# The first tile of a two-layer recommender kernel: two passes of 256 columns, or one of 512

### What is the reference?

```python
# x: (2048, 32, 64), W1: (2048, 1024), W2: (1024, 512), W3: (512, 64), Wc: (64 + 496, 1), all float32
gram = jnp.einsum('bnd,bmd->bnm', x, x)
pairs = gram[:, _IU, _JU]                       # the 496 pairs n < m
flat = x.reshape(x.shape[0], -1)
h = _batchnorm(jax.nn.relu(flat @ W1 + b1), g1, beta1)   # mean and variance over the 2048 rows
h = _batchnorm(jax.nn.relu(h @ W2 + b2), g2, beta2)
hof = h @ W3 + b3
inter = jnp.concatenate([hof, pairs], axis=1)
return inter @ Wc + bc
```

### Which lines change?

The first tile becomes one pass of 512 columns. Its x is loaded in four parts of four steps each (before: three parts, of 4, 4 and 8 steps, in each half of the rows). W1's rows and the columns of x are dealt to the steps in runs of four features and no longer one by one. There are 32 warm-up products where there were 22. `fill_c` is cut in fours of its 31 small products, which run after POOL's weight splits of steps 5 to 12; Wc is loaded after the ninth weight tile and not after all of x and the parameters. The parameters are transposed at step 13 and not between the passes, and the coefficients are built at step 12. x of the second tile is loaded in a left and a right half of its features, and its first slice alone is turned ahead of it (before: three). The tile numbers `v` fall by one.

```diff
-V_B = TILES + 1
+V_B = TILES
-WARM_UP = 22
+WARM_UP = 32
-C_AT = KT - 6
+C_AT = KT - 4
+PAR_AT = KT - 3
+FILL_FROM, FILL_BY = 5, 4
+PARTS = tuple((k, k + 4) for k in range(0, KT, 4))
+X_SP = {0: 0, 2: 1, 5: 2, 8: 3}
+X_ACT = {0: 1, 2: 2, 5: 3}
+X1_LEFT_AT, X1_RIGHT_AT = 9, 12
-PARTS = ((0, 4), (4, 8), (8, KT))
+TURNED = (2, 3, 4, 5, 7, 8, 9, 11, 12, 13, 15, KT)
...
-            return W1[P * lo:P * hi, 0:HALF].rearrange("(p t) n -> t p n", t=hi - lo)[k - lo]
+            return W1[P * lo:P * hi, 0:HALF].rearrange("(a t e) n -> t a e n", t=hi - lo, e=DK)[k - lo]
...
         # SyncE
+            for k in range(KT):
                 load_w1(0, k)
+                if k in X_SP:
+                    load_part(sp, X_SP[k], (0, 1))
+                if k == KT // 2:
+                    sp.dma_start(wc_pairs, Wc[HO:HO + NC, :].rearrange("a o -> o a").to_broadcast([P, NC])
+                                 ).then_inc(c_loaded, 16)
...
+            sp.wait_ge(w_hi, TILES)
+            load_w1(1, 0)
+            load_w1(1, 1)
+            sp.wait_ge(turned, KT // 2)
+            load_x(sp, 1, (0, 1), x_left, LEFT)
+            sp.wait_ge(turned, KT)
+            load_x(sp, 1, (0, 1), x_loaded, RIGHT)
+            load_w1(1, 2)
+            load_w1(1, 3)
...
         # POOL
             for k in range(KT):
                 lo_of_w1(0, k)
-            fill_c()
+                if k >= FILL_FROM:
+                    at = (k - FILL_FROM) * FILL_BY
+                    fill_c(range(min(at, NF - 1), min(at + FILL_BY, NF - 1)))
...
         # TensorE, in tile1
+                    if turn_constants and k == PAR_AT:
+                        pe.wait_ge(pool_set, 4)
+                        pe.wait_ge(par_loaded, 96)
+                        pe.transpose(ps_par, par_rows, ident[0:NPAR, 0:NPAR]).then_inc(par_turned, 1)
...
-            tile1(0, cols=slice(0, HB), weights=0, reuse_banks=False)
-            pe.wait_ge(pool_set, 4)
-            pe.wait_ge(par_loaded, 96)
-            pe.transpose(ps_par, par_rows, ident[0:NPAR, 0:NPAR]).then_inc(par_turned, 1)
-            tile1(1, cols=slice(HB, NT), reuse_banks=False, turn_c=True)
-            tile1(2, pairs=0, weights=1)
+            tile1(0, weights=0, reuse_banks=False, turn_constants=True)
+            tile1(1, pairs=0, weights=1)
...
         # VectorE
+            def turn_first(k):
+                lo, hi = PARTS[PART_OF[k]]
+                if k == lo:
+                    dve.wait_ge(x_part[PART_OF[k]], 64)
+                dve.transpose(turned_slot(True, k),
+                              x_raw[:, :, 32 * lo:32 * hi].rearrange("p b (a t e) -> p b a t e", t=hi - lo, e=DK)[:, :, :, k - lo, :]
+                              ).then_inc(turned, 1)
...
+            def first_tile():
+                for kk in range(TURNED[0]):
+                    turn_first(kk)
+                for k in range(KT):
+                    lo_of_x(0, k, True, first=True)
+                    if k + 1 < len(TURNED):
+                        for kk in range(TURNED[k], TURNED[k + 1]):
+                            turn_first(kk)
+                    if k == PAR_AT + 1:
+                        dve.wait_ge(par_turned, 1)
+                        dve.tensor_copy(par[:, :], ps_par).then_inc(par_ready, 1)
+                    if k == C_AT:
+                        build_c()
+                    if k == KT - 1:
+                        add_transpose_of_c()
+                dve.wait_ge(x_left, 64)
+                turn(1, 0, True)
```

More of the change, by code:

```diff
@@ L54 @@
 HB = NT // 2
-HALVES = (slice(0, BLKS // 2), slice(BLKS // 2, BLKS))
-V_B = TILES + 1
+V_B = TILES
 V_END = V_B + TILES
 LAG = HL_SLOTS
-WARM_UP = 22
+WARM_UP = 32
 NC = NF * (NF - 1) // 2
-C_AT = KT - 6
-X_PART2_AT = 8
-X_HALF1_AT = 6
-LEFT_AT = 5
+NC = NF * (NF - 1) // 2
+C_AT = KT - 4
[5 more added lines that the diff above has]
+X1_LEFT_AT, X1_RIGHT_AT = 9, 12
 LEFT, RIGHT = slice(0, NT // 2), slice(NT // 2, NT)
-PARTS = ((0, 4), (4, 8), (8, KT))
+TURNED = (2, 3, 4, 5, 7, 8, 9, 11, 12, 13, 15, KT)
 PART_OF = [i for i, (lo, hi) in enumerate(PARTS) for _ in range(lo, hi)]
@@ L148, in build @@
         ps_k = ps[0][:, 0:1]
-        x_part = [[sem(f"x_part{h}{i}") for i in range(len(PARTS))] for h in range(2)]
-        x_first = sem("x_first")
+        x_part = [sem(f"x_part{i}") for i in range(len(PARTS))]
         x_left = sem("x_left")
@@ L206, in build @@
         VE = [K2 // 2, K2 // 2]
-        W_FROM = (0, 2, V_B)
+        W_FROM = (0, 1, V_B)
         AT_W2 = list(range(TURNED_EARLY + 1, KT, 2))
@@ L226, in w1_rows, with load_part @@
             lo, hi = PARTS[PART_OF[k]]
-            return W1[P * lo:P * hi, 0:HALF].rearrange("(p t) n -> t p n", t=hi - lo)[k - lo]
-        def load_part(eng, half, part, quarters):
+            return W1[P * lo:P * hi, 0:HALF].rearrange("(a t e) n -> t a e n", t=hi - lo, e=DK)[k - lo]
+        def load_part(eng, part, quarters):
             lo, hi = PARTS[part]
@@ L233, in load_part, with load_x, reload_x @@
             for q in quarters:
[L234 to L238, removed]
+                eng.dma_start(x_raw[32 * q:32 * q + 32, :, 32 * lo:32 * hi],
+                              x_v[0, :, :, P * lo + q * wide:P * lo + (q + 1) * wide]).then_inc(x_part[part], 16)
+        def load_x(eng, n, quarters, done, cols=slice(0, NT)):
             for q in quarters:
-                eng.dma_start(x_raw[32 * q:32 * q + 32, groups, cols],
-                              x_v[n, :, groups, q * NT + cols.start:q * NT + cols.stop]).then_inc(done, 16)
-        def reload_x(eng, v, n, quarters, done=x_loaded, groups=slice(0, BLKS)):
+                eng.dma_start(x_raw[32 * q:32 * q + 32, :, cols],
+                              x_v[n, :, :, q * NT + cols.start:q * NT + cols.stop]).then_inc(done, 16)
+        def reload_x(eng, v, n, quarters):
             eng.wait_ge(turned, v * KT)
-            load_x(eng, n, quarters, done, groups)
+            load_x(eng, n, quarters, x_loaded)
         block = ctx.enter_context(nc.Block())
@@ L257, in load_w1 @@
                 sp.dma_start(w_stage(w, k), w1_rows(w, k)).then_inc(w_loaded[k], 16)
[L259 to L263, removed]
-                load_w1(0, k)
[L265 to L269, removed]
+            for k in range(KT):
+                load_w1(0, k)
+                if k in X_SP:
[3 more added lines that the diff above has]
+                                 ).then_inc(c_loaded, 16)
             for i, v in enumerate((b1, g1, beta1)):
@@ L288, in _ @@
                 load_w1(1, k)
-            reload_x(sp, TILES - 1, TILES - 2, (0, 1))
-            reload_x(sp, TILES, TILES - 1, (0, 1))
+            with sp.Fori(2, TILES) as n:
+                reload_x(sp, n, n, (0, 1))
             reload_x(sp, V_B, 0, (0, 1))
@@ L325, in _, with fill_c @@
             pool.memset(row(setup[:, 2:TILES, :]), 0.0).then_inc(pool_set, 1)
[L327 to L332, removed]
+            def fill_c(rows):
+                if rows.start == 0:
+                    pool.wait_ge(pool_set, 7)
+                    pool.wait_ge(c_loaded, 16)
+                for i in rows:
                     n = NF - 1 - i
+                    at = i * (2 * NF - i - 1) // 2
                     pool.tensor_scalar(c_rows_of[:, i, i + 1:NF], wc_pairs[:, at:at + n], row_is[:, i:i + 1], None,
                                        ALU.mult).then_inc(c_rows, 1)
-                    at += n
             def lo_of_w1(w, k):
@@ L355, in _ @@
                 lo_of_w1(0, k)
-            fill_c()
+                if k >= FILL_FROM:
+                    at = (k - FILL_FROM) * FILL_BY
+                    fill_c(range(min(at, NF - 1), min(at + FILL_BY, NF - 1)))
             for k in range(KT):
                 lo_of_w1(1, k)
-                x_plus_lo(2, k)
+                x_plus_lo(1, k)
             with pool.Fori(2, TILES) as n:
                 for k in range(KT):
-                    x_plus_lo(n + 1, k)
+                    x_plus_lo(n, k)
             for k in range(KT):
@@ L369, in _ @@
         def _(act):
-            load_part(act, 0, 0, (2, 3))
-            load_part(act, 0, 1, (2, 3))
+            load_part(act, 0, (2, 3))
             act.wait_ge(pool_set, 1)
@@ L380, in hi_of_w1, with hi_of_x @@
                 act.copy(w_hl[:, k, 0, :], w_stage(w, k)).then_inc(w_hi, 1)
-            def hi_of_x(v, k, many, cols=slice(0, NT), first=False):
+            def hi_of_x(v, k, many, first=False):
                 act.wait_ge(turned, v * KT + k + 1)
@@ L385, in hi_of_x @@
                     act.wait_ge(pe_steps, v * KT + k - HL_SLOTS + 1)
-                act.copy(x_hl[:, k % HL_SLOTS, 0, cols], turned_slot(many, k)[:, cols]).then_inc(x_hi, 1)
+                act.copy(x_hl[:, k % HL_SLOTS, 0, :], turned_slot(many, k)).then_inc(x_hi, 1)
             def relu1(s, v, n):
@@ L393, in relu1 @@
                     if m < MT - 1:
-                        act.wait_ge(m_done, (v - 2) * (MT - 1) + m + 1)
```

(113 more changed lines are left out.)

### What does the profiler show before the change?

How to read it: one execution, slowest core, us unless ns; L and a number is a source line. 1 busy time by engine, 2 the same in 40 slices (tenths; PEclk the granted TensorE clock), 3 DMA queues, 4 the chain that set the end, 5 groups by cost and what they waited for, 6 DMA issues and landing times.

```text
span 491.9 us, 7292 instructions
## 1 busy us (share of the span) xinstructions
PE 483.2 (98%) x2328; PEld 404.4 (82%) x2328; DVE 352.0 (72%) x590; ACT 167.6 (34%) x291; POOL 167.9 (34%) x154
## 2 busy tenths in 40 slices
PE   8989999999999999999999999999999999999996
PEld 8989988888888888888888888888888888888883
DVE  3997898799858995699879825843785574642576
ACT  3642643332222312353324222322433373342321
POOL 4968499973434443577970000000000000000000
PEclk9999999999999999999999999999999999999999
DMA  9999426900590039722940193078013000000000
GB/s 224 314 263 297 146 87 159 247 1 1 128 216 0 0 80 260 194 68 88 247 92 1 47 230 67 0 151 190 0 31 140 16 1 1 0 0 0 1 1 2
DMA packets 31628, 49.06 MB, mean 100 GB/s; under 512 B 2760, under 2 KB 11116, under 8 KB 31600
## 3 DMA queue, kind: packets, MB, share of 16 engines
q1 hardware_dynamic: 20368, 31.94, 25.6%
q10 hardware_dynamic: 11232, 16.78, 14.6%
HBM read 48.70 MB, written 0.01 MB: 99 GB/s over the span
## 4 chain that ended last, share of the span: by engine, by line
PE 87%; SPq 5%; DMA 4%; DVE 2%; ACT 1%; issue 1%; ACTq 0%; DVEq 0%
PE ps L512 27%; PE ps L513 27%; PE ps L514 27%; PE ps L538 3%; PE ps L539 3%; SPq L234 2%; DMA h<-in_L_rec_beta_dram 2%; DMA x_raw<-in_r_x_dram 2%; SPq L257 2%; DVE sum_in L876 1%; ACT x_hl L386 0%; SPq L271 0%; ACT w_hl L380 0%; DVE st L838 0%; PE ps L589 0%
## 5 line engine op out<-in xcount | busy, mean ns | idle before, releaser
L512 PE MATMUL ps<-x_hl,w_hl 128*128 128x512 f32 (+1 forms) x576 | 212.2, 368 | 1.8 <-DVE x_hl L677 1.6
L513 PE MATMUL ps<-x_hl,w_hl 128*128 128x512 f32 (+1 forms) x576 | 211.7, 368 | 0.0
L514 PE MATMUL ps<-x_hl,w_hl 128*128 128x512 f32 (+1 forms) x576 | 210.8, 366 | 0.0
L512 PEld LDWEIGHTS ps<-x_hl,w_hl 128*128 128x128 f32 x576 | 108.4, 188 | 21.6 <-issue 1.2
L514 PEld LDWEIGHTS ps<-x_hl,w_hl 128*128 128x128 f32 x576 | 108.6, 189 | 18.6
L513 PEld LDWEIGHTS ps<-x_hl,w_hl 128*128 128x128 f32 x576 | 108.5, 188 | 17.5
L386 ACT CAST x_hl<-xT 128x512 fp32r<-128x512 f32 (+1 forms) x96 | 56.0, 585 | 154.5 <-PE ps L514 83.6
L677 DVE TENSOR_TENSOR x_hl<-xT,x_hl 128x512 fp32r<-128x512 f32 (+1 forms) x96 | 68.9, 719 | 48.6 <-ACT x_hl L386 46.3
L344 POOL TENSOR_TENSOR w_hl<-h,w_hl 128x512 fp32r<-128x512 f32 x48 | 70.0, 1471 | 15.8 <-issue 9.7
L677 DVE TENSOR_TENSOR x_hl<-h,x_hl 128x512 fp32r<-128x512 f32 (+1 forms) x48 | 40.7, 851 | 28.4 <-ACT x_hl L386 26.9
L350 POOL TENSOR_TENSOR xT<-xT,x_hl 128x512 f32<-128x512 f32 x32 | 43.3, 1353 | 36.7 <-DVE x_hl L677 35.5
(11 more groups left out here) (95 smaller groups left out, 357.6 us busy)
## 6 DMA issues: line engine op xcount, KB each, us to landing
h<-in_L_rec_W_dram SPq DMA_DIRECT2D x48, 256.0 KB, 7.7
x_raw<-in_r_x_dram ACTq DMA_DIRECT2D x12, 1024.0 KB, 15.0
x_raw<-in_r_x_dram SPq DMA_DIRECT2D x12, 1024.0 KB, 12.4
x_raw<-in_r_x_dram SPq DMA_DIRECT2D x8, 256.0 KB, 9.5
x_raw<-in_r_x_dram ACTq DMA_DIRECT2D x8, 256.0 KB, 9.6
x_raw<-in_L_rec_W_dram SPq DMA_DIRECT2D x1, 2048.0 KB, 9.2
x_raw<-in_r_x_dram ACTq DMA_DIRECT2D x8, 128.0 KB, 9.0
x_raw<-in_r_x_dram SPq DMA_DIRECT2D x8, 128.0 KB, 8.2
```

Source lines behind the costliest of these rows:

```text
L512: pe.matmul(acc, w_hi_ap, x_hi_ap, start=start, stop=False)
L513: pe.matmul(acc, w_hi_ap, x_lo_ap, start=False, stop=False)
L514: return pe.matmul(acc, w_lo_ap, x_hi_ap, start=False, stop=stop)
```

### How fast was the old version?

| | |
|---|---|
| median of 3 runs | 493.56 us (493.46 to 496.77) |
| the profiled execution | 493.63 us |
| its span | 491.9 us |
| TensorE busy | 483.2 us (98%) |
| VectorE busy | 352.0 us (72%) |
| ScalarE busy | 167.6 us (34%) |
| POOL busy | 167.9 us (34%) |
| granted TensorE clock, mean | 0.999 of full speed |
| DMA over the span | 49.06 MB, mean 100 GB/s |

### What was expected?

TensorE was taken to bound the first tile: warm-up to 11.7 us, 44.1 us of matmuls and 0.7 us kept put the second tile at 56.5 us, 2.2 us earlier; with a 0.2 us adjustment, 491.4 us, range 490.0 to 493.6.

### Faster or slower?

The edit cost 0.9% of the run time.

The changed kernel takes 498.4 us against 494.6 us (medians of 11 runs each), a ratio of 1.009 with a 95% interval of 1.0076 to 1.0104: slower by 0.9%, where 491.4 us had been forecast. The span of the profiled execution is 496.7 us (491.9 before).

A forecast was written before the change was run, and what follows sets the result against it.

The forecast's parts named there:

- the landing time of Wc: First tile: Wc, now queued after nine of sixteen weight tiles, expected near 20 us; before, POOL's first small product came at 35.8 us.
- the strongest way to be slower: POOL waits for Wc, holding back weight splits and reduction; step 13 some 14 us late, about 505 us; chance 0.08 over 1%.
- Two passes of 256 columns: First tile: two halves cost hardly more than one whole, 0.118 us per 256-column matmul against 0.228 us per 512-column one.
- the matmuls of the whole pass: First tile on TensorE: 192 matmuls at about 0.23 us each take 44.1 us, against 50.33 us before.
- 46.4 us for the halves: Kernel before, first tile: the half matmuls are some 46.4 us of the 50.33 us, the rest is waiting.
- The operands: Start of first tile: first part of x in at 8.5 to 9 us, operands ready near 11, just under the warm-up.
- the warm-up: Ahead of the first tile: 32 products at 0.33 us each end near 11.7 us, 3.3 us later than before.
- the thinner lead of VectorE into the second tile: After the second tile's start the work is the same; 0.2 us was set aside for VectorE's smaller lead there.
- POOL's spread products: First tile on POOL: spread rows need 11.3 us beside 16 x 1.44 us, 34 us within 44 us, so should fit.

### Why was the prediction wrong?

**The main cause.** The change is slower because POOL, which works in order, meets the wait for Wc at step 5, with the weight splits of the later steps and the rest of its small products behind it. Wc landed at 28.2 us, and POOL stood 8.28 us. From there on it worked without a stop until 48.5 us, VectorE then reduced and masked the coefficients, and TensorE could start step 13 only at 53.45 us, about 6.9 us later than at full speed. With Wc's transfer put ahead of the second part of x, and nothing else changed (called Wc early below), the kernel took 493.05 us and not 498.4 (0.9988 of the kernel before, against 1.009). With the transfers left alone and the products reading a tile that is always there, it took 492.59 us, which rules out the traffic as such.

**The step that failed** was the landing time of Wc: the prediction said "I expect it near 20 us", as it is queued behind nine of sixteen weight tiles. It was issued at 15.8 us, behind SyncE's share of all four parts of x as well, and took 12.2 us to land. The kernel before had shown the hint: there its transfer was issued at 25.45 us and POOL could start only at 35.8, over 10 us later, on queues that were just as full. A position in the list of issues is not a landing time; the time from issue to landing, read in the same stretch, has to be added.

The path itself was named as the strongest way to be slower, priced at 505 us for Wc at 35.8 us, and given a chance of 0.08 for over 1%. That pricing was sound: Wc came 7.6 us earlier than that, which makes 505 - 7.6 = 497.4 us, and 498.4 us were measured. What was wrong was the landing time put into it, and with it the chance. What sets step 13 shows in four traces. In the changed kernel, with Wc early, without the wait for Wc, and with three slices turned ahead, POOL's last small product ends at 48.5, 42.7, 42.9 and 43.1 us, and step 13 starts 4.9 us behind it each time.

**The gap at step 6 and the clock** were not foreseen: the very next split was late as well, TensorE stood 3.6 us and then ran 13 matmuls at a granted clock of 0.50, 2.7 us more. They explain where TensorE spent the time, but they didn't set it, as both lie inside the 6.9 us by which step 13 was late anyhow. That is worked out from the trace and not shown by a run of its own; the run with 22 warm-up products, told below, shows a smaller loss of the same kind waited out at step 13.

**What held.** Two passes of 256 columns are hardly dearer than one of 512. The prediction said 44.1 us for the matmuls of the whole pass; 192 starts 0.227 us apart make 43.6. (Its 46.4 us for the halves don't follow from its 0.118 us: 384 of them make 45.5. The sum doesn't use them.) The operands were said to be ready near 11 us, and the first step started at 10.93 us. After the start of the second tile the work was the same, 433.1 us in both kernels. So without the wait for Wc the kernel lies where it was forecast to within 1 to 2 us (493.05 and 492.59 us against 491.4), and even then its median is only 0.1 to 0.3% below that of the kernel before, the 0.1% within the noise.

**Mis-sized: the warm-up**, taken as 0.33 us for each of the 32 products, ending at 11.7 us. It ended at 10.84 us. In the changed kernel the profile has 7 of its matmuls in each us from 2 to 4 us and 11 from 6 to 10 us, so the ten added products cost less than the average of the first 22.

**Mis-sized: the thinner lead of VectorE into the second tile**, taken as 0.2 us. TensorE waits 1.18 us for the first relu, where it waited 0.16 us before the change: ScalarE must round three slices ahead of that relu, and they were turned too late for it. With Wc early and three slices turned ahead that wait was gone and the kernel took 492.32 us (0.9971 of before, 0.995 to 0.9992).

**Mis-sized: POOL's spread products.** They do fit in the pass, as was said, but they are wanted before step 13: with Wc early, 31 products and seven splits take from 20.6 to 42.7 us, and reduction and masking end at 46.9 us, so step 13 still stands 1.1 us.

**The ten added warm-up products** bought nothing in time. With Wc early, 22 of them gave 492.99 us against 493.05 for 32: the clock fell at the start, but the lost time, about 1.6 us, was waited out at step 13 anyhow.

### What carries over to other kernels?

Before a wait is put into the middle of an engine's work, ask what stands behind it in that engine's order: small products that nobody needs for 20 us held back the splits that TensorE needed at once. Take a transfer's landing from issue time plus the time to landing seen in the same stretch, not from its place in the list. And don't add up the gaps that follow from one late event: follow each chain from it to where it meets TensorE again. The one that ends last sets the time; here 6.3 us of gap and low clock disappeared in a wait of 6.9 us that stood further on.

### What did the runs show of the hardware?

The granted clock fell to 0.50 (1.2 GHz) behind TensorE gaps of 3.6 us (13 matmuls at 0.427 us) and of 3.0 us (some eight), and not behind gaps of 1.1 to 1.4 us. The Trainium skill, "TensorE: Matmul & The Clock Gate", section "HAM oscillation — how this bites in real kernels", tells of waits between bursts of matmuls after which the next burst starts at the low clock; the traces here agree.

The same page of the Trainium skill, "TensorE: Matmul & The Clock Gate", gives in its section "Back-to-back issue gap" N / 2.4 + 2.5 ns for the isolated gap between two matmuls at full clock, which makes an estimate of 215.8 ns for 512 columns and 109 ns for 256; for a sustained stream with weight loads the Trainium skill's section gives about 131 ns for 512 columns. These traces show more than either: 227 ns, and 18.00 / 152 = 118 ns for 256 columns. At the low clock the Trainium skill's N / 1.2 in that section makes an estimate of 426.7 ns for 512 columns, which is what was measured, 0.427 us.

A stretch of waiting can swallow a fallen clock: with 22 warm-up products and not 32, a loss of about 1.6 us at the start of the pass moved the second tile by 0.08 us, since a wait of 1.06 us at step 13, set by POOL and VectorE, was gone.
